# A gated recurrence with a ternary feed-forward block: the first attention pass nine steps earlier in the set-up

## What was changed

The first attention pass of chunk 0 is taken nine steps ahead in iteration -2 (`LEAD`). For that x of chunk 0 is loaded ahead of the first raw weights, after the parameter columns; the raw input matrix, the raw output matrix, the modulation matrices and the spread condition vector lie in other buffers, and waits for the old ones go or are replaced. The weight batches are cast at steps 0 to 8 and then every second step from 16 to 28; the modulation products 2 to 5 move to steps 7, 8, 10 and 12. The absolute value and the sign's scale of the modulation rows are computed on ScalarE, the low part of the output matrix on GpSimd. The softplus and its exponential stand at the head of their engines.

```diff
...
-        win_raw = rfg[:, :, :, :].rearrange("p a g t -> p (a g) t")
-        wout_raw = [rc, rd]
+        win_raw = xs[:, :, :, :].rearrange("p a k t -> p (a k t)").bitcast(f32).rearrange("p (k n) -> p k n", k=KD)
...
-        wm = [x1n, xri]
-        silb = rb[:, :, :].rearrange("p g t -> p (g t)").rearrange("p (k b m) -> p k b m", k=KD, b=B)
+        wm = [x1n, xri, x1n, z, x1n, z]
+        silb = ev[:, :, :].rearrange("p a t -> p (a t)").rearrange("p (k b m) -> p k b m", k=KD, b=B)
...
-        gw = ra
+        gw = rd
...
-        MOD_SLOT = (0, 0, 4, 6, 7, 9)
+        MOD_SLOT = (0, 0, 7, 8, 10, 12)
...
-        PREP_SLOT = (0, 1, 2, 3, 5, 6, 8, 9, 11, 12, 13, 14, 18, 22, 26, 28)
+        PREP_SLOT = (0, 1, 2, 3, 4, 5, 6, 7, 8, 16, 18, 20, 22, 24, 26, 28)
+        LEAD = 9
...
-            def load_wmod(par, slot):
-                sp.dma_start(wm[slot][:, :, :],
-                             wmod[:, par * D:(par + 1) * D].rearrange("(k p) n -> p k n", p=P))\
-                  .then_inc(sg[f"wmod_in{slot}"], 16)
+            def load_wmod(n):
+                sp.dma_start(wm[n][:, :, :], wmod[:, n * D:(n + 1) * D].rearrange("(k p) n -> p k n", p=P))\
+                  .then_inc(sg[f"wmod_in{n % 2}"], 16)
...
 
-            for t in range(3):
-                load_raw(t)
...
+            load_z(0)
+            for t in range(3):
+                load_raw(t)
+            load_wmod(0)
+            load_wmod(1)
             load_raw(3)
-            load_wmod(1, 1)
+            sp.dma_start(win_raw[:, :, :], W_in.rearrange("(k p) n -> p k n", p=P)).then_inc(sg["win_in"], 16)
+            load_gates()
             for t in range(4, 3 * HM):
                 load_raw(t)
+                if t == 8:
+                    sp.wait_ge(sg["mod_read"], 1)
+                    load_wmod(2)
                 if t == 5:
-                    sp.dma_start(win_raw[:, :, :], W_in.rearrange("(k p) n -> p k n", p=P)).then_inc(sg["win_in"], 16)
-                    load_gates()
-                if t == 8:
                     for g in range(NG):
                         sp.dma_start(wout_raw[g][:, :, :],
                                      W_out[g * 2 * P:(g + 1) * 2 * P, :].rearrange("(k p) n -> p k n", p=P))\
                           .then_inc(sg["wout_in"], 16)
-                    load_z(0)
-                if t % 3 == 2 and t // 3 < 5:
-                    n = t // 3 + 1
-                    sp.wait_ge(sg["mod_read"], n - 1)
-                    load_wmod(n, n % 2)
                 if t == 17:
+                    sp.wait_ge(sg["t1_done"], KD)
+                    load_wmod(3)
+                if t == 23:
+                    sp.wait_ge(sg["mod_read"], 3)
+                    load_wmod(4)
+                if t == 29:
+                    sp.wait_ge(sg["mod_read"], 4)
+                    load_wmod(5)
+                if t == 32:
                     sp.wait_ge(sg["mod_read"], 5)
                     load_x1(0)
...
+                    pe.wait_ge(sg["g_free"], KD)
...
+                            last = mm(PX[b][:, :], silb[:, k, b, :], wm[n][:, k, :], start=k == 0, stop=k == KD - 1)
...
-                        if i_is(i, -2):
-                            pe.wait_ge(sg["row_made"], 2)
...
-                            pe.wait_ge(sg["wsplit_lo"], 4)
+                            pe.wait_ge(sg["wout_lo"], NG)
...
                     elif i_is(i, -1):
-                        pe.wait_ge(sg["g_free"], j + 3)
+                        pe.wait_ge(sg["row_made"], 2)
...
-                    if a1 and hm == 12:
+                    if a1 and hm + lead == 12:
                         t1(0)
                         t1(1)
-                    if a1 and hm == 13:
+                    if a1 and hm + lead == 13:
                         w_in(0)
                         w_in(1)
-                    if a1 and hm == 14:
+                    if a1 and hm + lead == 14:
                         gates(0)
                         gates(1)
...
-                    if a1 and hm == 12:
+                    if a1 and hm + lead == 12:
                         t1(2)
                         t1(3)
-                    if a1 and hm == 13:
+                    if a1 and hm + lead == 13:
                         w_in(2)
                         w_in(3)
-                    if a1 and hm == 14:
+                    if a1 and hm + lead == 14:
                         gates(2)
                         gates(3)
...
+            act.wait_ge(sg["sp_step"], 1)
+            A(spw[:, 2, :], spw[:, 1, :], ACT.Exp, scale=-1.0).then_inc(sg["exp_made"], 1)
+
+            def keep_row(n):
+
+                act.wait_ge(sg["mod_read"], n + 1)
+                for b in range(B):
+                    step = B * (n // 3) + b
+                    if step:
+                        act.wait_ge(sg["row_step"], 2 * step)
+                    A(gw[:, 0, :], PX[b][:, :], ACT.Abs).then_inc(sg["row_abs"], 1)
+                    act.wait_ge(sg["row_step"], 2 * step + 1)
+                    A(gw[:, 1, :], gw[:, 1, :], ACT.Identity, scale=2.0, bias=mone[:, :]).then_inc(sg["row_sign"], 1)
 
             def set_up(hm):
                 if hm == 2:
-                    act.wait_ge(sg["sp_step"], 1)
-                    A(spw[:, 2, :], spw[:, 1, :], ACT.Exp, scale=-1.0).then_inc(sg["exp_made"], 1)
-                if hm == 3:
                     act.wait_ge(sg["win_in"], 16)
                     A(win[:, 0], win_raw[:, :, :], ACT.Copy, scale=WS).then_inc(sg["wsplit_hi"], 1)
                     act.wait_ge(sg["wg_in"], 16 * 4)
                     A(wg[:, 0], wg_raw, ACT.Copy, scale=WS).then_inc(sg["wsplit_hi"], 1)
+                if hm == 9:
+                    keep_row(2)
+                if hm == 14:
+                    keep_row(5)
...
-                            act.wait_ge(sg["wsplit_lo"], 1)
...
-                        act.wait_ge(sg["mod_read"], 6)
+                        act.wait_ge(sg["mod_read"], 2)
...
-                        act.wait_ge(sg["row_made"], 2)
...
-                    if i_is(i, -2):
-                        act.wait_ge(sg["wsplit_lo"], 4)
...
+                    if i_is(i, -1):
+                        act.wait_ge(sg["row_made"], 2)
...
-                    if a1 and hm == 12:
+                    if a1 and hm + lead == 12:
                         for k in range(KD):
                             e1(k)
-                    if a1 and hm == 13:
+                    if a1 and hm + lead == 13:
                         e2(0)
                         e2(1)
-                    if a1 and hm == 14:
+                    if a1 and hm + lead == 14:
                         for kt in range(KD):
                             e3(kt)
...
-                    if a1 and hm == 13:
+                    if a1 and hm + lead == 13:
                         e2(2)
                         e2(3)
-                    if a1 and hm == 15:
+                    if a1 and hm + lead == 15:
                         decay()
...
-            dve.wait_ge(sg["sil_made"], 1)
-            for k in range(KD):
-                for b in range(B):
-                    last = V.tensor_copy(silb[:, k, b, :], silc[:, k, b:b + 1].to_broadcast([P, P]))
-            last.then_inc(sg["sil_spread"], 1)
...
-            def mod_rows(n, dst, step):
-
-                dve.wait_ge(sg["mod_read"], n + 1)
-                w, t = gw[:, 0, :], gw[:, 1, :]
+            def mod_rows(n, dst):
+
                 for b in range(B):
-                    V.tensor_copy(w, PX[b][:, :]).then_inc(sg["row_step"], 1)
-                    dve.wait_ge(sg["row_step"], step + 1)
-                    V.scalar_tensor_tensor(t, w, -1.0, w, ALU.mult, ALU.max).then_inc(sg["row_step"], 1)
-                    dve.wait_ge(sg["row_step"], step + 2)
-                    V.tensor_scalar(w, w, 0.0, 2.0, ALU.is_ge, ALU.mult).then_inc(sg["row_step"], 1)
-                    V.tensor_scalar(t, t, 0.25, None, ALU.max).then_inc(sg["row_step"], 1)
-                    dve.wait_ge(sg["row_step"], step + 4)
-                    V.scalar_tensor_tensor(dst[:, b, :], w, -1.0, t, ALU.add, ALU.mult).then_inc(sg["row_step"], 1)
-                    step += 5
-                    dve.wait_ge(sg["row_step"], step)
-                V.tensor_scalar(t[:, 0:1], t[:, 0:1], 1.0, None, ALU.mult).then_inc(sg["row_made"], 1)
+                    step = B * (n // 3) + b
+                    dve.wait_ge(sg["row_abs"], step + 1)
+                    V.tensor_scalar(gw[:, 1, :], PX[b][:, :], 0.0, None, ALU.is_ge).then_inc(sg["row_step"], 1)
+                    dve.wait_ge(sg["row_sign"], step + 1)
+                    V.scalar_tensor_tensor(dst[:, b, :], gw[:, 0, :], 0.25, gw[:, 1, :], ALU.max, ALU.mult)\
+                     .then_inc(sg["row_step"], 1)
+                    dve.wait_ge(sg["row_step"], 2 * step + 2)
+                V.memset(gw[:, 0, 0:1], 0.0).then_inc(sg["row_made"], 1)
...
+            softplus()
             def set_up(hm):
-                if hm == 2:
```

(72 more changed lines are left out.)

## What the kernel has to compute

```python
mod = (silu(c) @ wmod).reshape(B, 6, 1, -1)          # c [2, 512], wmod [512, 3072]
sa, ca, ga, sb, cb, gb = (mod[:, n] for n in range(6))
ga = (2 * (ga >= 0) - 1) * maximum(abs(ga), 0.25)    # the same for gb
h = layernorm(x) * (1 + ca) + sa
x = x + ga * rglru(h)
h = layernorm(x) * (1 + cb) + sb
x = x + gb * ffn(h)

def rglru(x):                                        # gated complex recurrence over the sequence
    x_h = x @ W_in + b_in
    gate_x = sigmoid(block_diag(x_h, Wg_x) + bg_x)
    gate_a = sigmoid(block_diag(x_h, Wg_a) + bg_a)
    log_a = -8 * gate_a * softplus(a_real)
    mag, ang = exp(log_a), a_imag * gate_a
    xr, xi = split(sqrt(1 - exp(2 * log_a)) * tile(gate_x) * x_h)
    hr, hi = complex_linear_scan(mag * cos(ang), mag * sin(ang), xr, xi)
    return concat(hr, hi) @ W_out + b_out

def ffn(x):
    gate, up = split(x @ ternary(w_gate_up).T)       # weights in {-1, 0, 1} times the mean |w| of groups of 64
    h = silu(gate) * up
    return (h / rms(h)) @ ternary(w_proj).T
```

## Where the time went without the edit

| | |
|---|---|
| median of three runs | 2093.62 us (2092.3 to 2094.31) |
| profiled execution, its own time | 2096.37 us |
| its span | 2094.7 us |
| granted TensorE clock over the span | 0.959 of full speed |
| busy: TensorE, VectorE, ScalarE, GpSimd | 92%, 74%, 53%, 19% of the span |
| first feed-forward product starts | 269.50 us |
| busy VectorE from 0 to 300 us | 230 us |
| first reduction of the first four weight batches | 9.61, 27.05, 35.38, 46.47 us |
| row pass of the second row set on VectorE | 94.55 to 100.5 us |

### Its profile

How to read it: one execution, slowest core, us unless ns; L and a number is a source line. 1 busy time by engine, 2 the same in 40 slices (tenths; PEclk the granted TensorE clock), 3 DMA queues, 4 the chain that set the end, 5 groups by cost and what they waited for, 6 DMA issues and landing times.

```text
span 2094.7 us, 27246 instructions
## 1 busy us (share of the span) xinstructions
PE 1936.3 (92%) x9186; PEld 1087.6 (52%) x9186; DVE 1555.8 (74%) x2448; ACT 1118.8 (53%) x1754; POOL 404.3 (19%) x425
## 2 busy tenths in 40 slices
PE   6551689999999999999999999999999999999996
PEld 4421245555555555555555555555555555555554
DVE  6859886877869696868778696968777786968532
ACT  5564564637374655646373746555473637454431
POOL 3322312111212111121112121111212121111211
PEclk9665799999999999999999999999999999999998
DMA  6421022323223232323232233323242332323232
GB/s 204 155 66 30 31 71 60 92 61 90 60 70 70 84 66 70 80 59 91 60 90 60 70 70 87 63 70 80 52 98 60 81 65 74 70 60 71 61 71 51
DMA packets 74345, 155.84 MB, mean 74 GB/s; under 512 B 8770, under 2 KB 16962, under 8 KB 74307
## 3 DMA queue, kind: packets, MB, share of 16 engines
q0 software_dynamic: 27136, 83.90, 21.0%
q1 hardware_dynamic: 47170, 71.46, 9.9%
HBM read 54.67 MB, written 33.55 MB: 42 GB/s over the span
## 4 chain that ended last, share of the span: by engine, by line
PE 80%; ACT 6%; DVE 2%; issue 2%; DMA 1%; ACTq 0%; POOL 0%; POOLq 0%; DVEq 0%
PE Y L458 21%; PE PG L448 20%; PE PU L448 20%; PE PX L313 9%; PE PX L390 7%; ACT ev L581 3%; PE PX L471 1%; ACT ra L623 1%; PE PX L364 1%; DMA hid<-sqr 1%; ACT rb L625 1%; DVE rfg L1022 0%; ACT hr L696 0%; ACT sqr L699 0%; DVE small L869 0%
## 5 line engine op out<-in xcount | busy, mean ns | idle before, releaser
L458 PE MATMUL Y<-wpr,hr 128*128 128x512 f32 x2048 | 566.4, 419 | 0.0
L448 PE MATMUL PG<-h,wgu 128*128 128x512 f16 x2048 | 491.9, 381 | 3.3 <-DVE h L935 2.5
L448 PE MATMUL PU<-h,wgu 128*128 128x512 f16 x2048 | 486.4, 380 | 0.1
L458 PEld LDWEIGHTS Y<-wpr,hr 128*128 128x128 f32 x2048 | 385.9, 189 | 104.2 <-issue 0.3
L689 ACT ACTIVATE hid<-PG 128x512 f32<-128x512 f32 x256 | 152.0, 594 | 414.4 <-PE PG L448 414.2
L696 ACT ACTIVATE hr<-hb 128x512 fp32r<-128x512 f32 x256 | 160.9, 629 | 346.4 <-DVE hb L1076 346.1
L1076 DVE SCALAR_TENSOR_TENSOR hb<-PU,hid 128x512 f32<-128x512 f32 x256 | 176.0, 688 | 198.3 <-PE PU L448 198.2
L448 PEld LDWEIGHTS PU<-h,wgu 128*128 128x128 bf16 x2048 | 201.1, 99 | 233.9 <-issue 3.5
L448 PEld LDWEIGHTS PG<-h,wgu 128*128 128x128 bf16 x2048 | 179.8, 98 | 257.9 <-issue 61.4
L1227 POOL TENSOR_TENSOR tick<-tick 128x1 f32<-128x1 f32 x128 | 65.0, 508 | 941.8 <-ACT sqr L699 838.7
L1081 DVE TENSOR_TENSOR hr<-hb,hr 128x512 fp32r<-128x512 f32 x256 | 174.0, 680 | 47.2 <-ACT hr L696 47.2
(11 more groups left out here) (164 smaller groups left out, 2407.5 us busy)
## 6 DMA issues: line engine op xcount, KB each, us to landing
hid<-sqr POOLq DMA_DIRECT2D x128, 512.0 KB, 4.5
z<-in_L_attn_x_dram SPq DMA_DIRECT2D x32, 512.0 KB, 4.0
x1n<-in_L_attn_x_dram SPq DMA_DIRECT2D x32, 512.0 KB, 4.1
out_dram<-x1n SPq DMA_DIRECT2D x32, 512.0 KB, 2.8
sqr<-in_L_ffn_w_gate_up_dram SPq DMA_DIRECT2D x32, 256.0 KB, 3.7
out_dram<-yb POOLq DMA_DIRECT2D x16, 512.0 KB, 5.6
out_dram<-ev POOLq DMA_DIRECT2D x16, 512.0 KB, 7.5
sqr<-in_L_ffn_w_proj_dram SPq DMA_DIRECT2D x16, 256.0 KB, 3.3
```

The source lines that it names most:

```text
L448: last = mm(bank[:, :], wgu[:, k, up * H + hm * P:up * H + (hm + 1) * P], h2[:, p, k, :], start=k == p == 0, stop=k == KD - 1 and p == 1)
L458: last = mm(Y[j][:, :], hr[:, hm % 4, p, j * P:(j + 1) * P], wpr[:, hm, :], start=hm == p == 0, stop=hm == HM - 1 and p == 1)
```

## A guess before measuring

VectorE was taken to bound the set-up. Scan start 149 us plus 16.8 us of batches, less 164.8 us, gave +1 us, with one or two more for GpSimd's contention: 2096 us, range 2083 to 2108.

## Timing with the edit

Run time went up by 0.9%.

The changed kernel takes 2112.57 us (median of four runs, 2110.93 to 2113.51) against 2093.68 us: 18.9 us more, a ratio of 1.009 with the interval 1.0075 to 1.0105. Its profiled execution has a span of 2110.9 us. The first feed-forward product starts at 287.75 us instead of 269.50 us, 18.25 us later. From there to the end the two profiled executions span 1823.2 and 1825.2 us: the whole difference lies in the set-up.

What follows compares the result with a forecast made beforehand.

Steps and rivals of the forecast that it cites:

- VectorE bounds the set-up: Up to the first feed-forward step at 269.5 us VectorE was taken as the limit, busy 24.50 of 25 us under the first scan.
- Work taken from VectorE, about 12 us: In the set-up, two row passes of about 6 us, some 2.5 us each staying, and the output matrix's split leave VectorE.
- The scan was to start at 149 us: Ninth batch at about 133 us, then transposes, a product and the second row pass, some 16 us; 148 us breaks even.
- Late loads, perhaps 8 us: At the kernel's start, parameter columns and 1 MB of x go ahead of the first weights, delaying the start perhaps 8 us.
- Three batches under the scan, 16.8 us: Three weight batches of 5.6 us each move into the scan, where no idle time hides them: 16.8 us added.
- one or two us for GpSimd's contention with the scans: Under the scan, GpSimd's contention with the scans was to add one or two us beyond the batches.
- The pass moved ahead was to fill the waits for GpSimd: In the set-up, the early attention pass was to fill waits of 2.64 us that each weight batch spends on GpSimd.
- The way to a slower kernel: Modulation loads queued between raw weights hold up the weights and the last row pass by 10 us or more: 2106 us.

## Afterwards

### Why the prediction was wrong

The forecast was 2096 us, no change, with 2108 us as the upper end; the kernel took 2112.57 us, 18.9 us more than before. "Slower by over 0.2%" had the largest of the three chances, 0.37, and that came, but by 0.9%. The whole difference arose in the set-up.

The main cause is idle time of VectorE ahead of the scan (the start of the recurrence of chunk 0), together with three weight batches that now lie under the scan, where VectorE is full. Neither alone costs much. With the changed kernel's batch slots alone in the kernel before, and the loads ordered so that no weight waits for long, the kernel took 2098.39 us, 3.8 us more than before. With everything else of the change, and the three batches ahead of the scan again, it took 2098.73 us, 4.8 us more. Both together cost 18.9 us. The reason shows in where the scan starts: taking the three batches out from ahead of it brought it 20.1 us forward in the kernel before, but only 12.9 us in the changed one, as VectorE then stood still 11.5 us for the last of the six modulation products, number 5, from which the second row set is made. Under the scan the three batches cost 24.2 us in the one and 25.7 us in the other. Moving two of the modulation products to earlier steps in the changed kernel, and touching nothing else, gave 6.35 us back (2106.22 us): product 5 started 9.3 us earlier and the scan 7.7 us earlier.

- **VectorE bounds the set-up.** This holds under the scan, where it is busy 84.83 of 91.11 us. Ahead of the scan it does not: VectorE was idle 51.5 of 164.8 us there before and is idle 72.5 of 157.7 us now, so there its waits count for as much as its work.
- **Work taken from VectorE, about 12 us.** Right in busy time: ahead of the scan it is 12.2 us less than in the kernel with the same slots and the pass at its old place. But the scan starts 13.0 us later than there, with 25.2 us more of waiting; its waits at the modulation rows are 21.7 us, where that kernel has none. A row pass of 6.0 us on VectorE alone still takes 5.7 us with half of its steps on ScalarE, because the two engines take turns and each turn has a wait of 0.7 to 0.8 us.
- **The scan was to start at 149 us.** This step failed: it started at 157.67 us, 8.7 us later, and that is the largest single miss. The ninth batch was forecast to be finished at about 133 us; it was finished at 139.6 us. The forecast names no wait at the first row pass, and VectorE had one of 4.3 us there, behind ScalarE's cast of a batch, and three of 0.7 to 0.8 us, 6.6 us in all. Behind the ninth batch the forecast had its transposes, one product and the row pass, 16 us; it took 18.1 us, as the transposes waited 1.1 us for product 4 (and took 2.5 us instead of 3 us), product 5 took 8.69 us instead of 7.75 us and the row pass 5.7 us instead of 5 us.
- **Late loads, perhaps 8 us.** The first batch's reduction came 5.8 us later (15.38 against 9.61 us), but the second one slightly earlier (26.65 against 27.05 us). The later start cost nothing by then, so it does not explain the miss.
- **Three batches under the scan, 16.8 us, and one or two us for GpSimd's contention with the scans.** The batches were right, at 16.45 us. The term for GpSimd was mis-sized: 5.1 us, and not in the scans. Four scans of the state take 5.17 us instead of 2.67 us beside GpSimd's multiply, but they do so in the kernel before as well; what was added are two elementwise operations of 3.77 us where they take 1.22 us. Left out were 4.2 us more of idle time, most of it 2.9 us for a square root that ScalarE reaches behind the cast of a batch. The stretch grew by 25.75 us, not by some 18 us. With the products moved earlier the scan did start at 149.98 us, as forecast, and the time was still 2106.22 us: this term is most of the rest of the miss.
- **The pass moved ahead was to fill the waits for GpSimd, 2.64 us in each weight batch.** Only five of the twelve batches ahead of the scan had such a wait in the kernel before, 13.3 us in all; with the new slots and the pass at its old place it was 13.2 us, with the early pass 8.4 us. So it filled some 5 us. But the pass has waits of its own on ScalarE, 25.3 us in all against 20.6 us at its old place, and they stood there as forecast (5.0 us ahead of the first split).
- **The way to a slower kernel.** It was named as modulation loads that hold up the weights and the last row pass, 2106 us. The last row pass was late, but behind products and transposes on TensorE: the load of matrix 5 was issued at 120.6 us and the matrix used at 143.19 us. Held-up weights were seen only with the new slots alone in the kernel before and its loads in their old order, where VectorE waited 28.2 us for them and the time was 2123.97 us; with the loads reordered this wait fell to 5.1 us.

With the three batches put ahead of the scan again, moving the products earlier in addition changed nothing (2098.60 against 2098.73 us). VectorE, busy with the batches, no longer waits for the last product. So the 6.35 us of the earlier products are contained in the 13.8 us that the batches give back, and the two do not add up.

What stays open: VectorE waits 25.3 us inside the early pass, against 16.8 us in the pass of the kernel that has the same slots, the old place and the loads in order. By the traces this is another part of the difference between those two kernels, but it is only argued. No run has the early pass with rows that are never late: the spread condition vector lies in a buffer that the pass must leave first, and another place for it was not tried.

### What to carry to other kernels

When work is moved to a place where an engine is full, count what it costs there and what its absence gives back at the old place. Three batches cost 24 to 26 us under the scan. Ahead of it their absence was worth 20.1 us as long as nothing else was late, and 12.9 us once VectorE had to wait for a row product instead. A serial chain over several engines (here a product, transposes, a product, then turns between two engines) belongs early, or beside work that can run meanwhile. And splitting one short elementwise pass over two engines that need each other's result shortened busy time, but hardly the time from its first step to its last (6.0 to 5.7 us).

### What the runs showed of the hardware

An operation of VectorE with two inputs in SBUF that starts inside GpSimd's multiply (4.26 us) stood still until it ended: 3.77 us for 128x1024 elements instead of 1.22 us, ending 1.07 us behind GpSimd. This was so at the same two places in all five kernels with six batches under the scan, and at neither in the three with three. A reciprocal, which has one input, took its normal 1.75 us inside the same multiply (168.56 us, with GpSimd busy from 166.99 to 171.25 us). The Trainium skill, page "SBUF — State Buffer", section "Who interferes with whom", says that a VectorE instruction with two SBUF inputs contends with a GpSimd instruction that reads SBUF, and that one with at most one SBUF input, outside the two-port modes, does not; this trace agrees, with 3.77 against 1.22 us and 1.75 us unchanged. The delay need not be the whole of GpSimd's operation: beside its scaling of the output matrix (103.07 us, 2.78 us long, one input) a two-input operation of VectorE that started at 103.19 us took 1.72 us instead of 0.96 us and ended before it. Nor is every operation with one input safe: beside GpSimd's subtraction that follows (105.94 us, 2.13 us long) VectorE's `TENSOR_SCALAR` of 128x24 elements took 0.49 us instead of 0.18 us and ended with it. For this kernel that means that the 2.7 us wait for GpSimd in a batch shrinks to 1.05 us with a reciprocal in it, but with one of these two-input operations it turns into 2.55 us of a longer operation.
